# Attention in bursts of eight key tiles, with its output stage woven into the experts

## The diff under test

In the attention, a phase works in three bursts of eight key tiles in place of six turns of four: in a burst, TensorE issues a pair of scores and a side job four times and then eight weighted sums. Side jobs get two pairs of PSUM banks in a ring, which the row of maxima also passes through, and scores get a ring of three banks (seven when no side jobs are left). Before the first phase 25 side jobs run in place of 20. The next query tile is set in the middle of a phase, and a phase's weighted sums end in the phase itself. Outputs are stored column by column. GpSimd adds the output norm's offset to the residual stream during the attention, and the experts' weights are loaded before it.

The output stage's block is gone. In the experts' block TensorE projects a group three groups ahead, ScalarE reads it from PSUM as squares and as a copy, VectorE sums the squares, GpSimd takes a power of minus one half, and VectorE scales, applies the gain and adds to the residual stream. The denominator enters the same sum of squares with the weight of epsilon, so that one power gives both the normalisation and the division.

```diff
...
@@ -927,12 +930,24 @@
         swin_block(0)
         swin_block(1)
 
+        kno, out2 = sb("kno", [128, B, N]), sb("out2", [128, C + 1])
+        wr, ew1, ew2 = sb("wr", [128, E]), sb("ew1", [128, E, HID]), sb("ew2", [HID, E, C])
+        eb2, number, br = sb("eb2", [128, E // 2]), sb("number", [TP, E]), sb("br", [TP, E])
+        def by_column(p):
+
+            return kno[:, 2 * p:2 * p + 2].rearrange("c b n -> c (b n)").rearrange("c (w b h) -> c w b h", b=2, h=HW)
+
+        expert_loads = ((wr[0:C], d["wr"][0:C]), (wr[C:], d["wr"][0:C]), (ew1[0:C], d["ew1"][0:C]),
+                        (ew1[C:], d["ew1"][0:C]), (ew2[:], d["ew2"]), (eb2[:], d["eb2"]),
+                        (number[:], d["number"].unsqueeze(0).broadcast_to([TP, E])),
+                        (br[:], d["wr"][C].unsqueeze(0).broadcast_to([TP, E])))
+
         with ExitStack() as part:
             def psb(name, shape, dt=F32):
                 return part.enter_context(nc.sbuf_tensor(name, shape, dt))
 
 
-            kno = psb("kno", [128, B + 1, N])
+            kno_late = psb("kno_late", [128, 2, N])
...
@@ -950,6 +965,14 @@
             def pair_group(n):
 
                 return group(n // GROUPS, GW * (n % GROUPS))
+
+            def keys(b):
+
+                return kno[:, 2 + b] if b < 2 else kno_late[:, b - 2]
+
+            def pair_keys(p):
+
+                return kno_late if p else kno[:, 2:4]
 
             def twice(ap):
 
...
                     for i, (a, v) in enumerate(((flip[:], 0.0), (keep[:, 0:1], 1.0), (keep[:, 1:2], 0.0), (out2[:, C:], 0.0),
                                                 (nmx[:], 0.0), (vst[0:C, :, VT - 1], 0.0), (basis[C:C + 1, :], 0.0),
                                                 (keep[0:1, 0:1], 0.0), (keep[C:C + 1, 0:1], 0.0), (keep[0:1, 1:2], 1.0),
-                                                (keep[C:C + 1, 1:2], 1.0), (out2[0:1, C:], 1.0), (out2[C:C + 1, C:], 1.0),
+                                                (keep[C:C + 1, 1:2], 1.0), (out2[0:1, C:], 8 * EPS ** 0.5), (out2[C:C + 1, C:], 8 * EPS ** 0.5),
...
@@ -1063,7 +1088,7 @@
                             norm_scalar(e, (n + 1) % 2, n + 1)
                         for half in range(2):
                             e.wait_ge(on["transposed"].sem, on["transposed"].at(2 * n + half + 1))
-                            e.activation(kno[0:C, 1 + 2 * p:3 + 2 * p, :].rearrange("c b (h w) -> c w b h", w=HW)
+                            e.activation(pair_keys(p)[0:C].rearrange("c b (h w) -> c w b h", w=HW)
                                               [:, w + 4 * half:w + 4 * half + 4],
                                               bank[half][0:C, 0:HALF].rearrange("c (w b h) -> c w b h", w=4, b=2),
                                               ACT.Identity, scale=keep[0:C, 0:1], bias=keep[0:C, 1:2]).then_inc(on["evacuated"].sem, 1)
...
 
-            AHEAD = jobs_for(0)
+            AHEAD = jobs_for(0) + 5
 
             def slots(b, q):
 
                 begin = b * JOBS + AHEAD + 13 * q
                 per_slot = [1] * 13
                 if q == QT - 1 and b < B - 1:
-                    per_slot[10:13] = [2, 2, 2]
+                    per_slot[0:3] = [2, 2, 2]
                 at = [begin + sum(per_slot[:i]) for i in range(14)]
                 top = min((b + 1) * JOBS + AHEAD if q == QT - 1 else (b + 1) * JOBS + max(13 * (q + 1) + AHEAD - JOBS, 0), B * JOBS)
                 return [range(min(at[i], top), min(at[i + 1], top)) for i in range(13)]
+
+            def ring(J):
+
+                return J + (J >= AHEAD) + sum(slots(b, q)[8].start <= J for b in range(B) for q in range(QT) if q < QT - 1 or b < B - 1)
+
+            def move(b, q):
+
+                before = QT * b + q - 1
+                return ring(slots(before // QT, before % QT)[8].start) - 1 if before >= 0 else AHEAD
+
+            def pieces_at(K):
+
+                return ps[:, 3 + 2 * (K % 2):5 + 2 * (K % 2)]
+
+            def score_bank(b, q, i):
+
+                if not slots(b, q)[0]:
+                    return bank[i % 7]
+                return bank[(26 * (QT * b + q) + i) % 3]
+
+            def score_banks(b, q):
+
+                return 3 if slots(b, q)[0] else 7
 
             with nc.Block() as block:
                 @block.tensor
@@ -1137,57 +1185,60 @@
                     def side(J):
 
                         b, j = divmod(J, JOBS)
-                        e.wait_ge(on["side_taken"].sem, on["side_taken"].at(J))
+                        M = pieces_at(ring(J))
+                        e.wait_ge(on["side_taken"].sem, on["side_taken"].at(max(ring(J) - 1, 0)))
                         if j < 4:
                             for half in range(min(2, QT - 2 * j)):
                                 at, c = slice(C * half, C * half + C), 2 * j + half
-                                last = e.matmul(M[:, half, 0:HALF], score2[at], kno[at, b + 1, HALF * c:HALF * (c + 1)],
+                                last = e.matmul(M[:, half, 0:HALF], score2[at], keys(b)[at, HALF * c:HALF * (c + 1)],
...
                         e.wait_ge(on["row_maximum"].sem, on["row_maximum"].at(VT * b + blocks_of(q)[-1] + 1))
-                        e.wait_ge(on["query_set"].sem, on["query_set"].at(QT * b + q))
+                        e.wait_ge(on["side_taken"].sem, on["side_taken"].at(move(b, q) - 1))
+                        X = pieces_at(move(b, q))[:, 0]
                         begin = 128 * blocks_of(q)[0]
                         for s in blocks_of(q):
                             last = e.transpose(X[0:C + 1, first_of(s) - begin:first_of(s) - begin + 128], nmx[:, s], ident[:])
-                        last.then_inc(on["maximum_moved"].sem, 1)
+                        last.then_inc(on["side_ready"].sem, 1)
 
                     def scores(b, q, t):
 
                         U = VT * (QT * b + q)
-                        e.wait_ge(on["attn_exponentials"].sem, on["attn_exponentials"].at(U + max(t - 2, 0)))
+                        e.wait_ge(on["attn_exponentials"].sem, on["attn_exponentials"].at(U + max(t + 2 - score_banks(b, q), 0)))
                         for half in range(2):
                             at = slice(C * half, C * half + C)
-                            e.matmul(S[(t + half) % 4][:, 0:HALF], kno[at, b + 1, 128 * (t + half):128 * (t + half + 1)],
+                            e.matmul(score_bank(b, q, t + half)[:, 0:HALF], keys(b)[at, 128 * (t + half):128 * (t + half + 1)],
                                      qp[at, b % 2, HALF * q:HALF * (q + 1)], start=True, stop=True
                                      ).then_inc(on["attn_scored"].sem, 1)
 
                     def last_scores(b, q):
 
                         U, n = VT * (QT * b + q), HALF // 2
-                        e.wait_ge(on["attn_exponentials"].sem, on["attn_exponentials"].at(U + VT - 3))
+                        e.wait_ge(on["attn_exponentials"].sem, on["attn_exponentials"].at(U + VT + 1 - score_banks(b, q)))
                         for half in range(2):
                             at = slice(C * half, C * half + C)
-                            last = e.matmul(S[half][:, 0:n], kno[at, b + 1, N - 128:N],
+                            last = e.matmul(score_bank(b, q, VT - 1 + half)[:, 0:n], keys(b)[at, N - 128:N],
                                             qp[at, b % 2, HALF * q + n * half:HALF * q + n * half + n], start=True, stop=True)
                         last.then_inc(on["attn_scored"].sem, 1)
 
                     def weighted(b, q, tiles):
                         U, n = VT * (QT * b + q), HALF // 2
-                        e.wait_ge(on["attn_exponentials"].sem, on["attn_exponentials"].at(U + tiles[-1] + 1))
                         if tiles[0] == 0:
                             e.wait_ge(on["attn_evacuated"].sem, on["attn_evacuated"].at(QT * b + q))
                         for t in tiles:
+                            if t % 2 == 0:
+                                e.wait_ge(on["attn_exponentials"].sem, on["attn_exponentials"].at(U + min(t + 2, VT)))
                             if t < VT - 1:
                                 half = t % 2
                                 last = e.matmul(O[C * half:C * half + C, 0:HALF], vst[:, b % 2, t], pexp[:, t % 8],
@@ -1198,38 +1249,40 @@
                                                     pexp[:, 8, n * half:n * half + n], start=False, stop=True)
                             last.then_inc(on["attn_weighted"].sem, 1)
 
-                    def phase(b, q, before):
+                    def phase(b, q):
                         jobs = slots(b, q)
-                        e.wait_ge(on["query_set"].sem, on["query_set"].at(QT * b + q + 1))
-                        for k in range(6):
-                            for J in jobs[2 * k]:
-                                side(J)
-                            scores(b, q, 4 * k)
-                            scores(b, q, 4 * k + 2)
-                            for J in jobs[2 * k + 1]:
```

(187 more changed lines are left out.)

84 lines of the change are left out of this document (16 added, 68 removed).

## What the kernel has to compute

```python
def _L0_attn_ref(x, ...):
    h = _layernorm(x, ln1_g, ln1_b)
    qkv = h @ qkv_w + qkv_b
    q, k, v = jnp.split(qkv, 3, axis=-1)
    rel_idx = coords[None, :] - coords[:, None] + (N - 1)   # clipped into a table of 1023
    attn = jnp.einsum('bnc,bmc->bnm', q, k) + bias_table[rel_idx]
    attn = jax.nn.softmax(attn, axis=-1) * scale
    out = jnp.einsum('bnm,bmc->bnc', attn, v)
    out = out @ proj_w + proj_b
    return _layernorm(out, ln2_g, ln2_b)

def _L0_ffn_ref(x, ...):
    xn = (x - mu) * rsqrt(var + EPS) * gamma + beta
    top_vals, top_idx = jax.lax.top_k(xn @ Wr + br, 2)
    w = softmax(top_vals)                                   # gates of two of eight experts
    y = sum(e: (gelu(xn @ W1[e] + b1[e]) @ W2[e] + b2[e]) * w_full[..., e])

h = h + _L0_attn_ref(_layernorm(h), ...)
h = h + _L0_ffn_ref(_layernorm(h), ...)
```

## Where the time went without the edit

| | |
|---|---|
| median of 3 runs | 2633.14 us (2632.37 to 2637.82) |
| the profiled execution | 2643.05 us, span 2641.3 us |
| TensorE busy | 2223.6 us (84%) |
| VectorE busy | 1704.6 us (65%) |
| ScalarE busy | 1205.4 us (46%) |
| GpSimd busy | 865.5 us (33%) |
| mean granted TensorE clock | 0.924 of full speed |

### Its profile

How to read it: one execution, slowest core, us unless ns; L and a number is a source line. 1 busy time by engine, 2 the same in 40 slices (tenths; PEclk the granted TensorE clock), 3 DMA queues, 4 the chain that set the end, 5 groups by cost and what they waited for, 6 DMA issues and landing times. The chain is left out here.

```text
span 2641.3 us, 44355 instructions
## 1 busy us (share of the span) xinstructions
PE 2223.6 (84%) x16456; PEld 1046.1 (40%) x16456; DVE 1704.6 (65%) x3431; ACT 1205.4 (46%) x2166; POOL 865.5 (33%) x465
## 2 busy tenths in 40 slices
PE   3259999894799978966899899999999999389997
PEld 0135555442355534432333333334333335344443
DVE  5668999776599976764455545555565564756664
ACT  1246666564466644662233333333333333056664
POOL 4746666424466654230000000000000002736665
PEclk9999999896699988975799999999999998589999
DMA  0000000000000000011000000000000000000000
GB/s 24 4 0 1 0 0 0 3 1 4 1 0 0 0 0 4 1 42 31 0 1 1 1 1 1 1 1 0 1 1 1 1 1 1 0 16 12 12 11 15
DMA packets 8772, 12.82 MB, mean 5 GB/s; under 512 B 4087, under 2 KB 6188, under 8 KB 8396
## 3 DMA queue, kind: packets, MB, share of 16 engines
q1 hardware_dynamic: 8652, 11.20, 1.7%
HBM read 4.77 MB, written 3.21 MB: 3 GB/s over the span
## 5 line engine op out<-in xcount | busy, mean ns | idle before, releaser
L248 POOL TENSOR_TENSOR stat<-stat,neghalf 112x8 f32<-112x8 f32 x112 | 186.6, 1666 | 1309.7 <-DVE stat L222 1305.6
L1246 ACT ACTIVATE pexp<-bank 128x448 f32<-128x448 f32 x672 | 314.6, 549 | 578.2 <-PE bank L1171 507.0
L1281 DVE TENSOR_REDUCE tmx<-bank 128x1 f32<-128x896 f32 x300 | 327.4, 1091 | 305.6 <-PE bank L1153 304.1
L548 POOL TENSOR_TENSOR kbd<-ksb,heads 64x3136 f32<-64x3136 f32 x70 | 387.4, 5534 | 261.5 <-ACT ksb L642 261.5
L1153 PE MATMUL bank<-kno,qp 64*128 64x448 f32 x1400 | 359.9, 589 | 60.2 <-DVE tmx L1281 45.7
L1193 PE MATMUL bank<-pexp,vst 128*64 128x448 f32 x1344 | 296.4, 555 | 0.0
L1171 PE MATMUL bank<-qp,kno 64*128 64x448 f32 x1344 | 286.9, 541 | 0.0
L584 PE MATMUL bank<-kbd,qwin 113*64 113x392 f32 x1060 | 243.0, 539 | 0.2
L1153 PEld LDWEIGHTS bank<-kno,qp 64*128 64x128 f32 x1400 | 113.9, 191 | 273.2 <-DVE tmx L1281 211.4
L694 DVE TENSOR_REDUCE mx<-bank 128x8 f32<-128x392 f32 x262 | 147.5, 563 | 94.4 <-PE bank L584 93.9
L661 ACT ACTIVATE P<-P 128x392 f32<-128x392 f32 x262 | 141.6, 540 | 130.0 <-DVE P L700 129.9
(11 more groups left out here) (167 smaller groups left out, 3281.4 us busy)
## 6 DMA issues: line engine op xcount, KB each, us to landing
kno<-kno SPq DMA_DIRECT2D x4, 784.0 KB, 7.3
out<-xr SPq DMA_DIRECT2D x28, 112.0 KB
px<-in_x SPq DMA_DIRECT2D x4, 196.0 KB
ew<-in_ew SPq DMA_DIRECT2D x3, 256.0 KB
biasT<-in_ext SPq DMA_DIRECT2D x1, 704.0 KB
biasQ<-in_extq SPq DMA_DIRECT2D x1, 704.0 KB
qwin<-in_ident SPq DMA_DIRECT2D x32, 9.4 KB
w<-in_w SPq DMA_DIRECT2D x6, 64.0 KB, 2.2
```

The source lines that it names most:

```text
L248: e.tensor_tensor(stat[:, 4, :], stat[:, 3, :], neghalf[:], ALU.pow).then_inc(on["rstd_ready"].sem, 1)
L548: e.tensor_tensor(kbd[0:C, k], ksb[:, :, 0:WN].unsqueeze(2).broadcast_to([C, NW, NH, WN]), heads[:].unsqueeze(1).unsqueeze(3).broadcast_to ...
L1246: e.activation(pexp[:, t % 8], S[t % 4][:, 0:HALF], ACT.Exp).then_inc(on["attn_exponentials"].sem, 1)
L1281: e.tensor_reduce(out=tmx[:, s, c // 2:c // 2 + 1], in_=M[:, :, 0:HALF], axis=mybir.AxisListType.XY, op=ALU.max).then_inc(on["side_taken"] ...
```

## A guess before measuring

The prediction took TensorE to bound the attention. Attention 41 us saved and the output stage net 44 us saved: 2633 less 85 is 2548 us, with 2512 to 2592 in 8 of 10 cases.

## Timing with the edit

New time over old: 0.9695, so faster.

The changed kernel takes 2556.18 us (median of 4 runs, 2552.91 to 2557.48) against 2634.34 us before. The ratio is 0.9695, 95% interval 0.9679 to 0.971, that is 76 to 85 us less; the medians are 78 us apart. The profiled executions have spans of 2641.3 and 2555.7 us, 85.6 us apart: the one before (2643.05 us) lay 9 us above its median.

What follows compares the result with a forecast made beforehand.

Steps and rivals of the forecast that it cites:

- the four terms: Forecast by stretch: output stage -70 us, experts +26, side jobs before the first phase -27, the attention's phases -14.
- The output stage: Between attention and experts: the 92.00 us block at clock 0.50 disappears; net 44 us saved after the cost in the experts.
- a chain of 22 us for its first group: Between attention and experts: about 22 us for the first output group stays when the block disappears.
- The price in the experts: Experts: eleven groups' projections, 176 matmuls at 0.12 us, add 21 us, plus about 5 us of new waits.
- The start of the attention: Before the first query tile: twenty side jobs, 61 us, become 25 at 1.35 us, 34 us; 27 us saved.
- The phases: Attention's steady part: 14 us saved, from waits and shape changes gained less alternating and exponential losses.
- waits for maxima: Attention's steady part: some 30 us of TensorE's waits for VectorE's maxima go.
- fewer changes of shape: Attention's phases: 0.26 us of each four-key-tile turn is changing shapes; halving the turns saves about 22 us.
- alternating: Attention's phases: alternating scores with maximum tiles in twos gives back about 18 us.
- slow exponentials: Attention's phases: with three score banks, VectorE's bias tiles set the pace; about 20 us lost over three images.
- Bursts of eight: Attention's phases: halving the turns saves about 22 us, alternating in twos gives about 18 us back.
- The strongest way to slower: Score pairs wait about 0.4 us, 336 times; contention in experts takes the output stage's gain: about 2680 us; slower 0.04.

## Looking back

### Why the prediction was right

It forecast 2548 us; the kernel took 2556 us, inside the range. The main cause of the outcome is that two stretches in which TensorE kept waiting for VectorE are gone. From the last weighted sum to the first expert layer 80 of 103 us went, at a price of 32 us in the experts, and ahead of the attention's first phase 31 of 62 us went. TensorE's granted clock was at its low level, 1.2 GHz, in both. The mechanism was forecast in both. That the number came so close is in part luck: the four terms were off by 10, 6, 4 and 8 us, with signs that nearly cancel (forecast -70, +26, -27 and -14 us; measured -80, +32, -31 and -6).

- The output stage. The prediction let a block of 92 us vanish and a chain of 22 us for its first group stay. From the last weighted sum to the first expert layer it was 103.0 us before and is 22.9 us after, so 80 us are gone instead of 70. The chain was right. The block was read too short, because it was cut at 2227 us, while TensorE had ended the attention at 2217.6 us. In the block each group took 5.98 us, and TensorE waited 2.47 of them for VectorE. The clock was 0.52, but it did not set the pace: with only the attention changed, TensorE entered the block at full clock, the groups again took 5.98 us, and the stretch was 101.2 us. TensorE's last wait, 28.88 us, ends with the transfer of the experts' weights, yet the transfer is not what it cost: until 2308.4 us the output groups themselves were being finished, and the first group that TensorE needed was normalised only 1 us before TensorE went on.
- A term at nothing. The prediction had no price for loading the weights ahead of the attention. There TensorE now waits 5.9 us in place of 1.5, so about 4.4 us go, against the 1 us that the early load gains behind the attention.
- The price in the experts. Forecast were 26 us; it was 32 us (320.7 to 352.7). A group took 21.8 us before and takes 24.2 us after, 2.4 us more: the 16 projection matmuls take 1.7 to 1.8, a wait for ScalarE that was not there before 0.35, and the idle time before the last transposes grew from 0.29 to 0.49. That is 26 us for the eleven groups that are projected there. The other 6 us fit a lower granted clock, 0.96 in place of 0.98. With the old attention and only this part of the change, the kernel took 2595.4 us, ratio 0.9856 (0.9841 to 0.9871): 34 to 42 us saved.
- The start of the attention. Forecast were 27 us saved, and it was 31 us (61.8 to 30.4). A second pair of banks takes a side job from 3.06 us to about 1.2 us, near the 1.09 us of VectorE's reduction. The forecast of 1.35 us per job was too cautious. With the old wait put back for these 25 jobs alone, the kernel took 2601.6 us, 45 us more, and the granted clock there fell from 0.94 to 0.50. The Trainium skill, "TensorE: Matmul & The Clock Gate", section "HAM oscillation — how this bites in real kernels", describes a kernel in which TensorE waits for a transfer before every tile and starts each tile cold, that is at the low clock. The trace agrees only in part: here too every job ran at the low clock, but the waits were for VectorE and lasted 1.2 us, where the page has 3 to 5 us.
- The phases. This step failed. Forecast were 14 us saved (waits for maxima 30, fewer changes of shape 22, less 18 for alternating and 20 for slow exponentials); it was 6 us (939.8 to 933.7). Even these 6 are hardly clear of the spread between executions: with the old attention the phases took 939.8 and 937.4 us in two kernels, with the new one 933.7, 934.3 and 937.1 us in three. The waits for maxima did go, 45 us to 1 us, which is 14 more than forecast. The mis-sized term is the wait for exponentials: it measured 41 us and not 20. Half of it was not foreseen. Where no side job separates two pairs of scores, three banks make TensorE wait 0.63 us each time, 33 times in the kernel without the bias; this happens at the start of every phase but the last. The other half is the bias, as forecast, but it also costs clock: without the bias on score tiles the phases were 31 us shorter, with 20 us less waiting.
- Bursts of eight. The gain was sized nearly right and its loss too low. With bursts of four in the changed kernel the phases were 21 us longer, of which 17 are the changes of shape (forecast 22) and 4 more waiting, and the whole kernel took 2583.6 us, 27 us more. But the order of scores and side jobs in twos costs 0.15 us per four key tiles, some 25 us over the 28 phases of six such turns (forecast 18). So a burst of eight takes 9.81 us where two old turns took 9.72.
- That the parts add up. The new attention alone took 2597.2 us, ratio 0.9861 (0.9846 to 0.9876). The two halves save 38 and 37 us, against 80 for the whole.

The strongest way to slower was a three-bank ring in which every pair of scores waits 0.4 us. It does not: 38 pairs wait in all. Where a side job follows the scores the next pair does not wait, except for five pairs near biased tiles.

What stays open: the account of the phases sums up only to about 10 us. The changes in waits, order and burst, the five side jobs that moved ahead and the clock give about +5 us by these numbers, and the stretch shrank by 6. Nor was it tried what four score banks would bring in the new order. The output stage changed in several ways at once (its place, its arithmetic, the early load), and no run separates them.

### What to carry to other kernels

Look first at stretches in which the costliest engine takes turns with another, and read which of the two sets the pace. Here a second pair of PSUM banks for 25 jobs, and moving a 103 us block, paced by VectorE, into a stage that has room on that engine, brought nearly all of the gain. A low clock in such a stretch costs something only where TensorE sets the pace. A transfer that is moved ahead to hide it can show up where it is issued, so look at the end of that stage too. A bank that is given to one ring is taken from another; before counting the waits that go, find the places where the smaller ring has nothing between two uses, such as the start of a phase and a tile with an extra step. When a reordering enlarges bursts, measure the new order at the old burst size as well, since the two effects can cancel.

### What the runs showed of the hardware

TensorE at the same shapes has a cost of order. Twenty-four matmuls of 448 columns took 4.86 us with the scores together and 5.01 us with scores and side jobs alternating in fours, with no wait between them in either case. Each extra change between the 64-row and the 128-row shape, there and back, cost 0.21 us in the timeline (two turns of 5.01 us against a burst of 9.81) and 0.20 us by TensorE's busy time in the phases.

The granted clock also fell where TensorE did not wait. In the output stage's block of the kernel before, it began at 1.00 and was at 0.50, the 1.2 GHz level, within 4 us, while TensorE ran 80 matmuls of 65 columns with no wait between them; the waits for VectorE came later:

```profile
2218.00:2220.00 2.00, 1.42 (x7) 1.46 (x8) 0.25 (x1) 0.00 (x0) 0.00 (x0) 1.00 0.00 0
2220.00:2222.00 2.00, 2.00 (x11) 2.00 (x12) 0.00 (x0) 0.00 (x0) 0.00 (x0) 0.83 0.00 0
2222.00:2234.00 12.00, 12.00 (x61) 12.00 (x61) 9.09 (x15) 1.89 (x3) 5.93 (x4) 0.50 0.00 1
```

The experts have such dips too. From 2293 to 2323 us in the changed kernel it was busy 29.16 of 30 us, and the clock was 0.83. The same matmuls there took twice their time for some 10 us:

```profile
2299.88 3.25 PE L1699 MATMUL bank<-out,kno 128*112 128x65 f32 x16
2303.06 1.76 PE L1680 MATMUL bank<-ehid,ew 128*64 128x448 f32 x4
```

Against these stand 1.79 us and 0.97 us elsewhere in the same stage. The kernel with the old attention and the one with bursts of four show such a dip too, each at another place; no run here shows why.
